# Keys of the last four key groups as three float32r products of split operands

### What does this kernel compute?

```python
x = x + attention(layernorm(x), ctx, ctx, pos, mask, Wq, Wk, Wv, Wo)
x = x + octonion_ternary_ffn(layernorm(x))

# in attention: 32 query heads, 8 key/value heads, head size 128
q = (query @ Wq); k = (key @ Wk); v = (value @ Wv)      # key = value = ctx
q = q * cos + rotate_half(q) * sin
k = k * cos + rotate_half(k) * sin
k, v = repeat(k, 4), repeat(v, 4)
attn = softmax(where(mask == 0, -1e9, q @ k.T / sqrt(128)))
x = (attn @ v) @ Wo
```

### Which lines change?

For groups 4 to 7 (counted from 0) the keys are the sum of three float32r products of parts. The context is split once, in slot 4: ScalarE copies the high part `c_hi`, GpSimd subtracts for `c_lo`. In slots 5, 7, 9 and 11 ScalarE copies the high part of the key weights of groups 4, 5, 6 and 7 to `k_hi`; the rest is written over the weights in `raw`, by GpSimd for groups 4 and 5, by VectorE for groups 6 and 7. The new buffers stand in the memory of others: `c_hi` in that of `normed`, `k_hi` in that of `rope_rows`, the rests of the weights in `raw` itself.

```diff
+FIRST_SPLIT, DVE_SPLITS = 4, 6
...
-        normed = sb("normed", [P, TILES, EMB], F32)
+        normed = handed_on("normed", [P, TILES, EMB], F32)
+        c_hi = sb("c_hi", [P, KT, TOK], F32R)
+        c_lo = sb("c_lo", [P, KT, TOK], F32R)
...
-        rope_rows = sb("rope_rows", [P, TILES, 2 * HEAD_DIM], F32)
+        rope_rows = handed_on("rope_rows", [P, TILES, 2 * HEAD_DIM], F32)
+        k_hi = sb("k_hi", [P, KT, HEAD_DIM], F32R)
...
-        raw = [sb(f"raw{i}", [P, KT, RAW_COLS], F32) for i in range(RAW_BUFS)]
+        raw, raw_lo = [], []
+        for i in range(RAW_BUFS):
+            raw.append(handed_on(f"raw{i}", [P, KT, RAW_COLS], F32))
+            raw_lo.append(sb(f"raw_lo{i}", [P, KT, RAW_COLS], F32R))
...
GpSimd
+            def context_lo():
+                pool.wait_ge(c_hi_ready, 1)
+                pool.tensor_tensor(c_lo[:, :, :], c_t[:, :, :], c_hi[:, :, :].bitcast(F32), ALU.subtract).then_inc(c_lo_ready, 1)
+
+            def key_weight_lo(g):
+                pool.wait_ge(k_hi_ready, g - FIRST_SPLIT + 1)
+                pool.tensor_tensor(raw_lo[g % RAW_BUFS][:, :, 0:HEAD_DIM], key_weights(g), k_hi[:, :, :].bitcast(F32),
+                                   ALU.subtract).then_inc(k_lo_ready, 1)
...
+                if n == 4:
+                    context_lo()
+                if n % 2 == 1 and FIRST_SPLIT <= n // 2 + 2 < DVE_SPLITS:
+                    key_weight_lo(n // 2 + 2)
                 expand_some(expanded, EXPANDS_IN.get(n, 0))
...
ScalarE
+            def key_weight_hi(g):
+                act.wait_ge(raw_in[g % RAW_BUFS], 16 * (g // RAW_BUFS + 1))
+                act.wait_ge(k_done, g)
+                act.activation(k_hi[:, :, :], key_weights(g), ACT.Copy).then_inc(k_hi_ready, 1)
...
                     weight_hi(n + 4)
+                if n == 4:
+                    act.activation(c_hi[:, :, :], c_t[:, :, :], ACT.Copy).then_inc(c_hi_ready, 1)
+                if n % 2 == 1 and FIRST_SPLIT <= n // 2 + 2 < KV_HEADS:
+                    key_weight_hi(n // 2 + 2)
...
VectorE (key_weight_lo as GpSimd's, on dve)
                     outputs_lo(n - 1)
+                if n % 2 == 1 and DVE_SPLITS <= n // 2 + 2 < KV_HEADS:
+                    key_weight_lo(n // 2 + 2)
...
TensorE, in keys(g)
-                for k in range(KT):
-                    ins = pe.matmul(k_ps[:, 0, :], raw[g % RAW_BUFS][:, k, 0:HEAD_DIM], c_t[:, k, :], start=(k == 0), stop=(k == KT - 1))
+                if g < FIRST_SPLIT:
+                    for k in range(KT):
+                        ins = pe.matmul(k_ps[:, 0, :], key_weights(g)[:, k, :], c_t[:, k, :], start=(k == 0), stop=(k == KT - 1))
+                else:
+                    pe.wait_ge(c_lo_ready, 1)
+                    pe.wait_ge(k_lo_ready, g - FIRST_SPLIT + 1)
+                    k_lo = raw_lo[g % RAW_BUFS][:, :, 0:HEAD_DIM]
+                    steps = [(a, b, k) for a, b in ((k_hi, c_hi), (k_hi, c_lo), (k_lo, c_hi)) for k in range(KT)]
+                    for s, (a, b, k) in enumerate(steps):
+                        ins = pe.matmul(k_ps[:, 0, :], a[:, k, :], b[:, k, :], start=(s == 0), stop=(s == len(steps) - 1))
```

More of the change, by code:

```diff
@@ L113, in sem, with handed_on @@
             return es.enter_context(nc.semaphore(name))
+        def handed_on(name, shape, dt):
+            with nc.sbuf_tensor(name, shape, dt) as t:
+                return t
         ident, ones = sb("ident", [P, P], F32), sb("ones", [P, P], F32)
@@ L213, in build @@
         pred_ready = sem("pred_ready")
+        c_hi_ready, c_lo_ready = sem("c_hi_ready"), sem("c_lo_ready")
+        k_hi_ready, k_lo_ready = sem("k_hi_ready"), sem("k_lo_ready")
         var_ready, std_ready, normed_ready = sem("var_ready"), sem("std_ready"), sem("normed_ready")
@@ L294, in pair_weights, with key_weights @@
             return raw[g % RAW_BUFS][:, :, at:at + 2 * HEAD_DIM]
+        def key_weights(g):
+            return raw[g % RAW_BUFS][:, :, 0:HEAD_DIM]
         PERMS = sum(OCT // (k & -k) for k in range(1, OCT))
@@ L598, in weight_lo, with key_weight_lo @@
                                   ALU.subtract).then_inc(wq_ready, 1)
+            def key_weight_lo(g):
+                dve.wait_ge(k_hi_ready, g - FIRST_SPLIT + 1)
+                dve.tensor_tensor(raw_lo[g % RAW_BUFS][:, :, 0:HEAD_DIM], key_weights(g), k_hi[:, :, :].bitcast(F32),
+                                  ALU.subtract).then_inc(k_lo_ready, 1)
             def x_rest(i):
```

### What does the profiler show before the change?

How to read it: one execution, slowest core, us unless ns; L and a number is a source line. 1 busy time by engine, 2 the same in 40 slices (tenths; PEclk the granted TensorE clock), 3 DMA queues, 4 the chain that set the end, 5 groups by cost and what they waited for, 6 DMA issues and landing times.

```text
span 196.4 us, 3943 instructions; the slowest of 8 cores (193.8 to 196.4 us)
## 1 busy us (share of the span) xinstructions
PE 187.5 (95%) x1416; PEld 156.7 (80%) x1416; DVE 124.8 (64%) x227; ACT 123.8 (63%) x329; POOL 80.5 (41%) x109
## 2 busy tenths in 40 slices
PE   7859999999999999999999999999999999999993
PEld 7326767988799898989989888897987767788992
DVE  0152665578986299989897986777875266423323
ACT  3033745489999638747665969897888815634441
POOL 1130133234143032331818896793774750433230
PEclk9978999999999999999999999999999999999999
DMA  6799999991193039129109506105411000000101
GB/s 166 193 312 301 290 324 314 314 325 57 42 305 138 0 120 314 49 97 316 72 0 286 198 13 236 41 3 175 128 50 41 10 0 0 3 2 3 57 0 53
DMA packets 14195, 26.27 MB, mean 134 GB/s; under 512 B 1568, under 2 KB 8480, under 8 KB 13152
## 3 DMA queue, kind: packets, MB, share of 16 engines
q1 hardware_dynamic: 13936, 25.50, 41.1%
q10 hardware_dynamic: 144, 0.26, 0.5%
q0 software_dynamic: 96, 0.26, 0.4%
HBM read 24.24 MB, written 0.52 MB: 126 GB/s over the span
## 4 chain that ended last, share of the span: by engine, by line
PE 86%; DMA 4%; DVE 3%; ACT 2%; SPq 1%; issue 1%; POOL 0%; DVEq 0%; ACTq 0%
PE ps L823 23%; PE ps L867 23%; PE ps L949 8%; PE ps L812 7%; PE ps L834 6%; PE ps L801 5%; PE ps L856 5%; PE ps L963 5%; DMA m_gu<-in_wqkv 4%; PE ps L844 2%; ACT by_sin L487 1%; PE ps L877 1%; DVE stats L756 1%; DVE by_cos L588 1%; DVE acc L637 1%
## 5 line engine op out<-in xcount | busy, mean ns | idle before, releaser
L368 POOL TENSOR_TENSOR q_rot<-by_cos,by_sin 128x512 f32<-128x512 f32 x16 | 22.3, 1394 | 32.2 <-DVE by_sin L592 32.2
L487 ACT ACTIVATE by_sin<-ps 64x512 f32<-64x512 f32 x32 | 18.9, 592 | 12.6 <-PE ps L823 12.4
L379 POOL TENSOR_SCALAR m_gu<-tern,signs 128x176 f16<-128x176 f16 x32 | 24.7, 788 | 0.0
L949 PEld LDWEIGHTS ps<-c_t,m_gu 128*128 128x128 f16 x352 | 21.2, 98 | 3.6 <-ACT by_cos L563 0.6
L451 ACT ACTIVATE probs<-ps,neg_max 128x64 f32<-128x64 f32 x64 | 19.2, 313 | 7.2 <-DVE neg_max L616 7.2
L867 PE MATMUL ps<-wo_hi,o_hi 128*128 128x512 f32 x56 | 23.7, 424 | 0.0
L949 PE MATMUL ps<-c_t,m_gu 128*128 128x128 f16 x352 | 22.9, 219 | 0.3 <-ACT by_cos L563 0.3
L373 POOL TENSOR_TENSOR probs<-probs,row_inv 128x256 f32<-128x256 f32 x16 | 9.8, 612 | 32.4 <-DVE row_inv L633 32.4
L823 PE MATMUL ps<-xr_hi,wq_hi 128*128 128x256 f32 x128 | 22.0, 293 | 0.8 <-DVE by_cos L588 0.8
L867 PE MATMUL ps<-wo_hi,o_lo 128*128 128x512 f32 x56 | 22.0, 393 | 0.0
L597 DVE TENSOR_TENSOR wq_lo<-raw,wq_hi 128x1024 fp32r<-128x1024 f32 x16 | 21.4, 1337 | 0.9 <-ACT wq_hi L481 0.8
(11 more groups left out here) (114 smaller groups left out, 379.9 us busy)
## 6 DMA issues: line engine op xcount, KB each, us to landing
raw<-in_wqkv SPq DMA_DIRECT2D x7, 1280.0 KB, 10.1
wo<-in_wo SPq DMA_DIRECT2D x8, 1024.0 KB, 7.0
m_gu<-in_wqkv SPq DMA_DIRECT2D x8, 256.0 KB, 8.0
raw<-in_wqkv SPq DMA_DIRECT2D x2, 512.0 KB, 7.7
h_hi<-in_w_gu SPq DMA_DIRECT2D x1, 704.0 KB, 14.8
h_lo<-in_w_gu SPq DMA_DIRECT2D x1, 704.0 KB, 15.8
raw<-tern_d SPq DMA_DIRECT2D x32, 22.0 KB, 2.0
acc<-in_x SPq DMA_DIRECT2D x1, 512.0 KB, 7.8
```

Of the source, the lines that this page charges most:

```text
L368: pool.tensor_tensor(q_rot[n % Q_BUFS][:, :, :, :].rearrange("p b h q -> p h b q"), by_sequence(by_cos[n % 2][:, :, :]), by_sequence(by_si ...
L379: pool.tensor_scalar(m_gu[:, w, kt, :, k, :], tern[w][:, (2 * kt) ^ k, :, :], signs[:, kt * OCT + k:kt * OCT + k + 1], 1.0, ALU.mult, ALU. ...
L487: ins = act.activation(by_sin[n % 2][b:b + 64], q_ps[a:a + 64], ACT.Copy, scale=Q_SCALE)
L949: ins = pe.matmul(gu_ps[m % GU_RING][w], m_gu[:, w, k, c, :, :].rearrange("p a d -> p (a d)"), part[:, k, at], start=(k == 0 and part is x ...
```

### How long did it take before?

| | before |
|---|---|
| median of 3 runs | 197.68 us (196.91 to 199.36) |
| profiled execution, its own time | 198.21 us |
| span of its slowest core | 196.4 us (cores: 193.8 to 196.4) |
| PE busy | 187.5 us (95%), 1416 instructions |
| VectorE (DVE) busy | 124.8 us (64%) |
| ScalarE (ACT) busy | 123.8 us (63%) |
| GpSimd (POOL) busy | 80.5 us (41%) |
| PE's share of the chain that ended last | 86% |
| of it the keys, L812 | 7% |
| granted TensorE clock, by core | 0.991 to 1.0 |

### Did it help?

The changed kernel takes 199.76 us (median of all 19 runs) against 197.88 us for the kernel before on the same chip (19 runs). The forecast was 196.6 us, with 198.2 us as its upper end.

What follows compares the result with a forecast made beforehand. TensorE was taken to bound the kernel where the change acts. 197.68 us minus 1.3 saved on its matmuls plus 0.2 given back made about 196.6 us, with a range of 195.2 to 198.2 us.

Steps and rivals of the forecast that it cites:

- a saving on TensorE of 1.3 us: Keys of four groups: twelve float32r matmuls replace eight passes in each, saving 0.32 us a group, 1.3 us for four.
- a give-back of 0.2 us: Where ScalarE or VectorE frees the queries' bank later, or in the last pairs: 0.2 us added in the sum.
- TensorE bounds the stage, and a saving there reaches the end: From 80 to 125 us the chain holds only matmul; PE time removed should shorten the run if other engines keep up.
- Twelve matmuls in 1.41 us, 0.32 us saved for a group: One group's keys: 24 such matmuls of the queries take 2.82 us, so twelve take 1.41 us instead of 1.73.
- The prices of the added work: Copies and subtractions for the parts: ScalarE 3.2 us, GpSimd some 5.6 us, VectorE 1.3 us, none on the chain before.
- the additions would be absorbed by the helpers, with a few tenths given back: Weight parts are made over half a pair before use, so helpers' added work costs only a few tenths of a microsecond.
- The strongest way to the other side: Before queries and keys, full helpers make PE wait for ScalarE's 3.2 and VectorE's 1.3 us: 200.9 us; GpSimd's rests could add.

### Why was the prediction wrong?

The time was forecast at 196.6 us and "within 2%", from a saving on TensorE of 1.3 us and a give-back of 0.2 us. The ratio of 1.0086 is inside the 2%, but the direction is the other one: it got slower, and 199.76 us lies above the forecast's upper end of 198.2.

**The main cause** is one instruction. GpSimd's subtraction for the context's low part runs while TensorE works on pair 5, where VectorE is full, and keeps VectorE's compare for the FFN's weights waiting until it has ended: 2.72 us instead of 0.57. VectorE's row inverses and GpSimd's scaling of the probabilities then come 2.1 us late, and TensorE, which had 0.2 us to spare, waits 1.9 us. With the context's split alone added to the old kernel, the stage (here always the time from the start of the first scores to the start of the last) grew from 116.5 us to 118.7 on cores at full clock. With the same two instructions moved 8 us earlier, into a gap of VectorE, it was 116.2 us in place of the changed kernel's 118.5. The amount of work was the same, so it is the place that costs. That the subtraction does it and not ScalarE's copy is shown less directly: the copy had ended five us before the compare began, and with only the subtraction cut into four pieces the compare fell from 2.72 to 1.06 us and TensorE's wait from 1.86 to 1.47 us.

**TensorE bounds the stage, and a saving there reaches the end:** right. The keys alone, as twelve float32r matmuls with no split at all, took 1.2 to 1.3 us off the stage and 1.3 us off the median span of a core (195.0 to 193.7 us).

**Twelve matmuls in 1.41 us, 0.32 us saved for a group:** right. They took 1.38 us, against 1.73.

**The prices of the added work:** GpSimd's subtraction of 1024 columns was put at twice 1.39 us, and alone it took 2.35 us. As work it was rather over-priced. In the changed kernel it took 3.38 us, because it had to wait for VectorE in turn (VectorE's subtraction before it ended at 74.62 us, 1.1 us after GpSimd's had started). Both engines' totals show such waits: in the profiles GpSimd is busy for 9.4 us more and VectorE for 5.0 us more, where 5.6 and 1.3 us had been priced in, as an instruction that is held up counts as busy.

**That the additions would be absorbed by the helpers, with a few tenths given back:** this is the step that failed, and with it the term of 0.2 us, which measured 3.2 us (118.5 us against 115.3 with the keys alone). It failed in three ways. It weighed each engine's added time against its own idle time, and GpSimd did have that; but its time was VectorE's too. And it took as the slack the half pair between a part's making and its use, while the slack that mattered was that of the scaling of pair 5's probabilities: 0.18 us in the trace of the kernel before, in the very stretch where VectorE was seen busy for 11.7 of 12 us. Nor was there half a pair for the first key group's rest: in the changed kernel without the context's split GpSimd ended it at 80.63 us and the keys started at 80.77 us, 0.16 us later than the queries ahead of them would have let them. Some 2.1 us of the 3.2 belong to the context's split: without it the stage is at 116.4 us.

**The other 1.1 us** come with the split of the key weights. With it alone, ScalarE's four copies and the four rests, the stage took 116.4 us against 115.3. TensorE's slot of pair 6 got 0.3 us longer, as the keys there wait for the rest just told of. The slot of pair 10 got 0.9 us longer: GpSimd's two rests start just ahead of VectorE's subtraction for the queries' weights, which takes 2.33 us instead of 1.22; GpSimd's five FFN expansions then start 1.5 us later against TensorE's scores of pair 9 and take 5.38 us instead of 4.94, and TensorE waits 0.65 us for the scaling behind them. This chain is read from the timeline, not isolated. With the context's split moved 8 us earlier, giving all rests to VectorE ended the loss at pair 6 but made the stage longer (116.8 us in place of 116.2): two of the rests ran into GpSimd's own additions and took 1.46 us each.

**The strongest way to the other side** was named as ScalarE's 3.2 us and VectorE's 1.3 us turning up as TensorE's waits, 200.9 us, with GpSimd's late rests as an afterthought. The side was the right one and the engine was not: ScalarE has no part in the main wait, and GpSimd's work was the cause, not by being late itself but by making VectorE late; a late rest of GpSimd's is behind only 0.3 us.

**The clock** added a little. On half of the cores TensorE's granted clock fell behind the wait, to 0.89 or less in the stretch of 12 us, and the next pair of queries took 4.07 us instead of 2.82 (core 0). On these the slot with the wait was 12.4 to 12.5 us instead of 11.2. But on the others a second wait of 0.7 us came in the slot of pair 10, which the slowed cores no longer had, so that in the changed kernel the two kinds differ by only 0.3 us. With the context's split alone there was no second wait to spare, and the fall cost the full 1.4 us (120.1 against 118.7).

The Trainium skill bears on the main cause. Its page "SBUF — State Buffer", section "Who interferes with whom", says that VectorE and GpSimd share one pair of SBUF ports as an exclusive lock, that VectorE asks for it with two SBUF inputs or in a two-port mode, which a `tensor_scalar` such as this compare can enter, and that whoever issues first keeps it for the whole instruction. The traces agree: the compare ended 0.4 us after GpSimd's subtraction, VectorE's subtraction for the queries' weights (`wq_lo`, two SBUF inputs) took 2.33 us behind a rest of 1.30 us, and its subtraction for the head outputs (`o_lo`, one input in PSUM) took its usual 0.69 us beside GpSimd's addition.

### What carries over to other kernels?

Price work for GpSimd twice: in its own time, and in that of the VectorE operations that it meets. Here a compare of 0.57 us took 2.72, and a subtraction of 1.22 us with two SBUF inputs took 2.33. Before placing it, look in the timeline at what VectorE runs there and at how long the result behind it lies before TensorE takes it; a gap of 3.6 us on VectorE, 8 us earlier, made the same subtraction free. Cutting the operation into four pieces saved only 0.4 us of the stage: the two engines took turns, and the three VectorE operations beside it each waited for a piece. And look up when a part is really finished: work at the end of a helper's turn for one pair can run while TensorE is already in the next.

### What did the runs show of the hardware?

- Both sides are held up. GpSimd's subtraction of 128x1024 took 2.35 us alone, 3.38 us behind a VectorE operation, and in four pieces between VectorE's operations 5.71 us.
- Twelve float32r matmuls of 128x256 took 1.38 us, and four float32 ones of the same shape, eight records in the trace, 1.73 us (432 ns each, 115 ns for one in float32r): at this shape splitting saves a fifth of TensorE's time at most, before anything is paid for the parts.
- A wait of 1.9 us on TensorE was followed by a lower granted clock on some cores and not on others of the same execution: on six of eight with the context's split alone, at the same wait of 1.86 us.
